# A selective-scan kernel: first and last chunk reordered, and identity transposes put into TensorE's gaps

## The edit

It has three parts. In the prologue, SyncE issues the first load of the second half of `u_stack` before a load of C, ScalarE spreads the first half of the first decays over the preparation, and VectorE makes the whole diagonal after the preparation. At the end, the last chunk's `post` leaves the slots and is written out: in three groups of tiles (two, one, one) with a bank each, the last product on VectorE where it was on POOL, the statistics' mean and variance of the single tiles by `bn_aggr`, the normalisations on VectorE, and three stores where there was one for each pair. And `keep_busy` has TensorE transpose the identity into an unused bank, before the first projection, between steps of the first preparation, and around the last sums.

```diff
--- before.py
+++ after.py
@@ -66,6 +66,7 @@
 STATS = {5: (0, 0), 9: (0, 1), 12: (1, 0), 15: (1, 1)}
 MEAN, SQUARES = slice(1, 6, 3), slice(2, 6, 3)
 LAST_SLOT = [6, 11, 14, UPC + 3]
+END = (slice(0, QT), slice(QT, QT + 1), slice(QT + 1, LT))
 
 
 class Chunk:
@@ -180,6 +181,9 @@
         stats = sb("stats", [P, LT // QT, QT * 3])
         rstd = sb("rstd", [P, LT])
         shift = sb("shift", [P, LT])
+        end_stats = sb("end_stats", [P, 6, 6])
+        end_moments = sb("end_moments", [P, 6, 2])
+        end_rstd = sb("end_rstd", [P, 6, 2])
 
         dbx = [pb(f"dbx{k}", [P, G // GB, GB, LS]) for k in range(2)]
         y = [pb(f"y{h}", [P, LT, P]) for h in range(H)]
@@ -191,7 +195,8 @@
             proj_ok b1_ok b2_ok b3_ok
             abs_z exp_z w_z ln_z rp_ok v_ok dtt_ok ut_ok u1_ok u2_ok u3_ok aarg_ok afirst_ok
             decay_ok decay0_ok scan_ok past_ok first_ok carry_ok dbx_ok prod_ok y_ok y_sum0 y_sum1
-            stats_ok lnv_ok rstd_ok shift_ok xn_ok xnt_ok out_ok""".split()
+            stats_ok lnv_ok rstd_ok shift_ok xn_ok xnt_ok out_ok
+            end_prod end_bn end_st end_ln end_rs end_xn end_tr end_xnt end_ffn end_out""".split()
         S = {n: sem(n) for n in names}
         c_in = [[sem(f"c_in{a}{b}") for b in range(NLS)] for a in range(NG)]
         xt_in = [sem("xt_in0"), sem("xt_in1")]
@@ -199,6 +204,22 @@
         u_first = [[sem(f"u_first{q}{part}") for part in range(PARTS)] for q in range(2)]
         u_out, u_in = [sem("u_out0"), sem("u_out1")], [sem("u_in0"), sem("u_in1")]
     
+        end, tail = Chunk(NCH), Chunk(NCH - 1)
+        spare = dbx[ring(end, 1, 2)][:, 0].rearrange("p g l -> p (g l)")
+        end_bank = [misc[0], misc[1], spare]
+        end_xnt_buf = [e_t[:, :, :].rearrange("p t d -> p (t d)").rearrange("p (h l) -> p h l", h=H),
+                       w_t[:, 0, :].rearrange("p (h l) -> p h l", h=H), w_t[:, 1, :].rearrange("p (h l) -> p h l", h=H)]
+
+        def end_tiles(g):
+
+            return range(END[g].start, END[g].stop)
+
+        def end_scalars(k, g, t):
+
+            m = 3 * k + g
+            mean = end_stats[:, m, 1 + 3 * t:2 + 3 * t] if g == 0 else end_moments[:, m, 0:1]
+            return mean, end_rstd[:, m, t:t + 1]
+
         block = ctx.enter_context(nc.Block())
 
 
@@ -344,16 +365,22 @@
             first_u_load(0, 2)
             first_u_save(1, 1)
             first_u_save(1, 2)
+            first_u_load(1, 0)
             c_load(first, 0, 1, None)
-            for part in range(PARTS):
-                first_u_load(1, part)
+            first_u_load(1, 1)
+            first_u_load(1, 2)
             for ng, ls in ((0, 2), (0, 3), (1, 0)):
                 c_load(first, ng, ls, None)
             sp.wait_ge(S["zero1_ok"], 1)
-            for i in range(NCH + 2):
+            for i in range(NCH):
                 for s in range(UPC):
                     slot(Chunk(i), s)
-            sp.wait_ge(S["stored"], 16 * 2 * NCH)
+            store(tail + -1, 1)
+            for g, done in ((0, 2), (1, 3), (2, 4)):
+                sp.wait_ge(S["end_out"], done)
+                sp.dma_start(out[rows(tail, len(end_tiles(g)) * P, END[g].start * P), :].rearrange("(t p) d -> p t d", p=P),
+                             xs[tail.par][:, END[g], :]).then_inc(S["stored"], 16)
+            sp.wait_ge(S["stored"], 16 * (2 * NCH + 1))
             sp.wait_ge(S["c_out"], 16 * NCH)
             sp.wait_ge(S["b_out"], 16 * NCH)
             for q in range(2):
@@ -429,16 +456,17 @@
             pool.wait_ge(S["aneg_ok"], 1)
             for s in range(UPC):
                 prep(first, s)
-            for i in range(NCH + 1):
-                for s in range(UPC if i < NCH else 4):
+            for i in range(NCH):
+                for s in range(UPC):
                     slot(Chunk(i), s)
+            slot(end, 1)
 
 
         @block.scalar
         def _(act):
-            def first_decays(steps):
-
-                for n in range(G):
+            def first_decays(steps, channels):
+
+                for n in channels:
                     nc.scalar.activation(decay[0][:, steps, n, 1:LS],
                                          dtt[0][:, 0, :].rearrange("p (s l) -> p s l", l=LS)[:, steps, 1:LS],
                                          ACT.Exp, scale=a_neg[:, 0, n:n + 1]).then_inc(S["decay0_ok"], 1)
@@ -674,17 +702,53 @@
                 act.wait_ge(S["proj_ps"], q + 1)
                 nc.scalar.activation(proj[:, q * QL:(q + 1) * QL], misc[q][0:PROJ, 0:QL], ACT.Identity,
                                      bias=proj_bias[:]).then_inc(S["proj_ok"], 1)
+            between = {7: range(0, 2), 9: range(2, 5), 10: range(5, G)}
             for s in range(1, UPC):
                 for place in range(2):
                     prep(first, s, place)
-            act.wait_ge(S["aneg_ok"], 1)
-            act.wait_ge(S["zero_ok"], 2)
+                if s == 7:
+                    act.wait_ge(S["aneg_ok"], 1)
+                    act.wait_ge(S["zero_ok"], 2)
+                if s in between:
+                    first_decays(slice(0, NLS // 2), between[s])
             act.wait_ge(S["dtt_ok"], 2)
-            for q in range(2):
-                first_decays(slice(q * NLS // 2, (q + 1) * NLS // 2))
-            for i in range(NCH + 2):
+            first_decays(slice(NLS // 2, NLS), range(G))
+            for i in range(NCH):
                 for s in range(UPC):
                     slot(Chunk(i), s)
+
+            def end_root(k, g):
+
+                m = 3 * k + g
+                act.wait_ge(S["end_st"], m + 1)
+                n = 2 if g == 0 else 1
+                var, scale = (end_stats[:, m, SQUARES], 1.0 / D) if g == 0 else (end_moments[:, m, 1:2], 1.0)
+                root = end_rstd[:, m, 0:n]
+                nc.scalar.activation(root, var, ACT.Ln, bias=eps_col[:], scale=scale).then_inc(S["end_ln"], 1)
+                act.wait_ge(S["end_ln"], m + 1)
+                nc.scalar.activation(root, root, ACT.Exp, scale=-0.5).then_inc(S["end_rs"], 1)
+
+            def end_xnt(g):
+
+                act.wait_ge(S["end_tr"], g + 1)
+                act.wait_ge(S["ffn_ps"], tail.times(LT))
+                n = P * len(end_tiles(g))
+                nc.scalar.activation(end_xnt_buf[g], end_bank[g][:, 0:H * n].rearrange("p (h l) -> p h l", h=H),
+                                     ACT.Copy).then_inc(S["end_xnt"], 1)
+
+            copy_y(tail, 0, slice(0, LT), LAST_SLOT[2])
+            copy_y(tail, 1, END[0], UPC - 1)
+            normalise_out(tail + -1, 1)
+            copy_y(tail, 1, END[1], UPC + 1)
+            end_root(0, 0)
+            copy_y(tail, 1, END[2], LAST_SLOT[3])
+            end_root(0, 1)
+            end_xnt(0)
+            end_root(0, 2)
+            end_xnt(1)
+            end_xnt(2)
+            for g in range(3):
+                end_root(1, g)
 
 
         @block.vector
@@ -862,24 +926,71 @@
                 last = nc.vector.tensor_tensor(own, own, ident[:], ALU.add)
             last.then_inc(S["tern_ok"], 1)
 
-            def first_diagonal(steps):
+            def first_diagonal():
 
                 dve.wait_ge(S["b0_in"], 16)
                 dve.wait_ge(S["mask_ok"], 3)
-                for l in steps:
+                for l in range(BL):
                     nc.vector.tensor_scalar(b_diag[0][:, :, l, :], b_rows_first[:], own_step[:, l:l + 1], None,
                                             ALU.mult).then_inc(S["b_first"], 1)
 
             for s in range(UPC):
                 for place in range(2):
                     prep(first, s, place)
-                if s == 5:
-                    first_diagonal(range(0, BL // 2))
-            first_diagonal(range(BL // 2, BL))
+            first_diagonal()
             add_past(first, 0)
-            for i in range(NCH + 2):
+            for i in range(NCH):
                 for s in range(UPC):
                     slot(Chunk(i), s)
+
+            def end_stats_of(k, g):
+
+                m = 3 * k + g
+                if k == 0:
+                    dve.wait_ge(y_sum[0], tail.times(1, 1))
+                    dve.wait_ge(y_sum[1], tail.times(2, 1 + g))
+                    rows = xs[tail.par][:, END[g], :]
+                else:
+                    dve.wait_ge(S["end_ffn"], g + 2)
+                    n = len(end_tiles(g))
+                    rows = end_bank[g][:, 0:n * D].rearrange("p (t d) -> p t d", t=n)
+                if g == 0:
+                    nc.vector.bn_stats(end_stats[:, m, :], rows.rearrange("p t d -> p d t")).then_inc(S["end_st"], 1)
+                else:
+                    nc.vector.bn_stats(end_stats[:, m, :], rows[:, 0, :]).then_inc(S["end_bn"], 1)
+                    dve.wait_ge(S["end_bn"], 2 * k + g)
+                    nc.vector.bn_aggr(end_moments[:, m, :], end_stats[:, m, :]).then_inc(S["end_st"], 1)
+
+            def end_norm(k, g):
+
+                dve.wait_ge(S["end_rs"], 3 * k + g + 1)
+                for t, tt in enumerate(end_tiles(g)):
```

(89 more changed lines are left out.)

## What the kernel has to compute

```python
proj = x @ x_proj_w.T + x_proj_b
dt_r, Bm, C = jnp.split(proj, [D_RANK, D_RANK + N], axis=-1)      # 64, 16, 16
dt = jax.nn.softplus(dt_r @ dt_proj_w.T + dt_proj_b)
A = -jnp.exp(A_log)
dA = jnp.exp(jnp.einsum('bld,dn->bldn', dt, A))
dBX = (dt * x)[..., None] * Bm[:, :, None, :]
# linear recurrence along l: h[l] = dA[l] * h[l-1] + dBX[l], written in the reference as a doubling loop
y = jnp.einsum('bldn,bln->bld', h, C)
x = _layernorm(x + y)
w_ternary = jnp.where(w > delta, 1.0, jnp.where(w < -delta, -1.0, 0.0))   # delta = 0.7 * mean(abs(w))
x = _layernorm(x + x @ (w_ternary * alpha).T + bias)
```

## The kernel as it stood

| what | value |
|---|---|
| time, median of 3 (lowest to highest) | 809.34 us (808.71 to 809.92) |
| the profiled execution: its time, its span | 807.23 us, 805.4 us |
| PE busy | 694.2 us (86%) |
| DVE busy | 734.7 us (91%) |
| ACT busy | 595.4 us (74%) |
| POOL busy | 683.7 us (85%) |
| granted TensorE clock, 100 to 700 us | 1.00 |
| granted TensorE clock, 783 to 787, 787 to 792, 792 to 796 us | 0.55, 0.50, 0.50 |
| granted TensorE clock, 36 to 48 us | 0.78 |
| DMA, 36 to 48 us | 294 GB/s, busy share 1.04 |

### Its profile

One profiled execution on the slowest core, in us unless ns is written; L12 is line 12 of the kernel. 1 busy time (PEld: TensorE's weight loads), 2 busy tenths in 40 slices (PEclk: granted clock), 3 DMA queues, 4 the chain that ended last, 5 costly groups with the idle time before them and its releaser, 6 DMA issues.

```text
span 805.4 us, 19510 instructions
## 1 busy us (share of the span) xinstructions
PE 694.2 (86%) x7206; PEld 609.3 (76%) x7206; DVE 734.7 (91%) x790; ACT 595.4 (74%) x1181; POOL 683.7 (85%) x574
## 2 busy tenths in 40 slices
PE   5488889798998979798897979899897989989885
PEld 3277788687887868787787868788786887878773
DVE  5569999999999999999999999999999999999981
ACT  4676688778788777878887777877877787787523
POOL 2159999898989989898989989899998999999980
PEclk9979999999999999999999999999999999999996
DMA  4868586684958667494956758596674858666100
GB/s 109 175 199 213 153 186 201 156 233 99 233 160 211 181 164 223 117 244 126 220 176 153 219 134 216 156 218 188 158 217 126 210 164 207 189 157 198 32 27 27
DMA packets 190019, 136.47 MB, mean 169 GB/s; under 512 B 84898, under 2 KB 169700, under 8 KB 189924
## 3 DMA queue, kind: packets, MB, share of 16 engines
q1 hardware_dynamic: 188962, 134.42, 62.8%
q10 hardware_dynamic: 962, 0.80, 0.3%
HBM read 111.59 MB, written 23.59 MB: 168 GB/s over the span
## 4 chain that ended last, share of the span: by engine, by line
POOL 74%; issue 21%; PE 2%; POOLq 1%; ACT 1%; DMA 1%; DVE 0%; SPq 0%; ACTq 0%; DVEq 0%
POOL states L423 65%; POOL past L391 7%; POOL a_first L406 2%; POOL carry L396 1%; PE misc L1044 1%; DMA w_proj<-in_xproj_t 1%; PE misc L1086 0%; POOLq L390 0%; POOLq L134 0%; PE misc L1030 0%; PE y L932 0%; PE misc L970 0%; POOLq L422 0%; ACT e_t L607 0%; PE misc L1042 0%
## 5 line engine op out<-in xcount | busy, mean ns | idle before, releaser
L423 POOL TENSOR_TENSOR states<-states,c_all 128x1024 f32<-128x1024 f32 x256 | 605.5, 2367 | 20.9 <-DVE states L724 2.1
L724 DVE TENSOR_TENSOR_SCAN states<-decay,dbx 128x1024 f32<-128x1024 f32 x256 | 583.4, 2280 | 21.3 <-ACT decay L455 8.9
L455 ACT ACTIVATE decay<-dtt,a_neg 128x508 f32<-128x508 f32 x504 | 327.4, 711 | 0.0
L904 PE MATMUL dbx<-b_diag,u_stack 128*128 128x64 bf16 x4096 | 273.5, 246 | 18.4 <-DVE states L724 15.4
L932 PE MATMUL y<-ident,states 128*128 128x128 f32 x2048 | 271.7, 276 | 9.5 <-POOL states L423 5.9
L904 PEld LDWEIGHTS dbx<-b_diag,u_stack 128*128 128x128 bf16 x4096 | 247.9, 122 | 36.9 <-DVE states L724 22.2
L932 PEld LDWEIGHTS y<-ident,states 128*128 128x128 f32 x2048 | 236.2, 143 | 37.1 <-POOL states L423 14.3
L391 POOL TENSOR_TENSOR past<-a_first,states 128x8 f32<-128x8 f32 x192 | 53.7, 279 | 55.6 <-DVE states L724 54.5
L1044 PE MATMUL misc<-w_ffn,e_t 128*128 128x256 f32 x256 | 74.3, 413 | 0.0
L496 ACT ACTIVATE u_parts<-misc 128x512 bf16<-128x512 f32 x32 | 19.1, 596 | 55.8 <-PE misc L979 55.8
L585 ACT ACTIVATE rstd<-stats,eps_col 128x2 f32<-128x2 f32 x64 | 18.7, 292 | 56.3 <-DVE stats L788 56.3
(11 more groups left out here) (75 smaller groups left out, 546.2 us busy)
## 6 DMA issues: line engine op xcount, KB each, us to landing
c_all<-c_scr SPq DMA_DIRECT2D x128, 512.0 KB, 4.9
u_stack<-u_scr SPq DMA_DIRECT2D x256, 128.0 KB, 3.7
u_scr<-u_parts SPq DMA_DIRECT2D x30, 384.0 KB, 4.4
out_y<-xs SPq DMA_DIRECT2D x32, 256.0 KB, 3.3
xt<-in_x_t SPq DMA_DIRECT2D x14, 512.0 KB, 5.1
b_diag<-b_scr SPq DMA_DIRECT2D x240, 8.0 KB
b_scr<-b_parts SPq DMA_DIRECT2D x16, 128.0 KB, 2.0
u_scr<-u_parts SPq DMA_DIRECT2D x6, 128.0 KB, 1.9
```

What stands on the lines that cost most here:

```text
L423: nc.gpsimd.tensor_tensor(h[:], h[:], c_all[:, g // H, ls], ALU.mult).then_inc(S["prod_ok"], 1)
L455: nc.scalar.activation(decay[g][:, :, j, 1:LS], dtt[c.par][:, h, :].rearrange("p (s l) -> p s l", l=LS)[:, :, 1:LS], ACT.Exp, scale=a_neg[ ...
L724: nc.vector.tensor_tensor_scan(out=states[r][:].rearrange("p g l -> p (g l)"), data0=decay[g][:, ls].rearrange("p g l -> p (g l)"), data1= ...
L904: last = nc.tensor.matmul(dbx[r][:, b, :, k * BL:(k + 1) * BL].rearrange("p g l -> p l g"), u_stack[c.par][:, blk, h * P:(h + 1) * P], b_d ...
```

## Forecast, written ahead of the run

The prediction took single chains of waits at fill and drain to set the time, the steady part being unchanged. It summed 809.3 - 8 (end) - 3.5 (prologue) = 797.8 us, range 794.5 to 802.

## Measured

The edit saved 1.3% of the run time.

The kernel with the change took 799.07 us, the median of four runs (798.22 to 801.39); the kernel before took 809.63 us beside it (808.71 to 810.48). The ratio is 0.9874, 95% interval [0.9851, 0.9898]: 10.2 us faster, between 8.3 and 12.1. The spans of the profiled executions are 8.3 us apart, 805.4 and 797.1 us.

A forecast was written before the change was run, and what follows sets the result against it.

The forecast's parts named there:

- 8 from the end: Drain: the last normalisation, which ended at 802.86, was counted at about 795, taking 8 us off the end.
- 3.5 from the prologue: Pipeline fill: of 4.5 us gained by earlier u, earlier loads and faster early matmuls, 3.5 us counted as kept.
- 1.1 to the product on VectorE: Drain: the last product, on POOL from 783.65 to 786.00, would take about 1.3 us on DVE, saving 1.1.
- 2.9 to the clock: Drain: a busy TensorE gives back 0.9 us in the last eight transposes, some 2 in later transposes and feed-forward matmuls.
- some 4 to the overlap: Drain: three tile groups with own banks overlap, and only one tile waits for the last product: some 4 us more.
- the second half lands 4 earlier if the bandwidth holds: Prologue: the second half of u_stack, which the third fill at 42.02 waits for, would arrive 4 us earlier.
- The first fill: Prologue: starting at 32.66 and taking 1.89 us before, it would start near 28.5 and take about 1.1.
- The faster early matmuls: Prologue: faster matmuls ahead of the first fill would add 1 to 2 us to the gain.
- The rival: Prologue and last products: without a held clock, each block of 18 inserted transposes costs double; about 811 us, slower 0.02.

## Looking back

### Why the prediction was right at the end and wrong in the prologue

**The main cause.** The gain is made at the end of the kernel: the new order of the drain lets a scan go ahead of a small operation, keeps TensorE at full speed, and shortens the chain behind the last scan. With the end's part of the change alone and the old prologue it took 798.4 us against 808.3, ratio 0.9888; the whole change took 799.1 against 809.6, ratio 0.9874. In the traces, 9.0 us go from the start of the last scan but two to the end. The prediction was 797.8 us, as 8 from the end and 3.5 from the prologue; the end gave 1 more than that and the prologue nothing. The two misses point opposite ways, so part of how near the sum came is luck.

**What the 9.0 us are made of.**

| part | us | where it is read |
|---|---|---|
| the last scan but one goes ahead of a small VectorE operation | 1.6 | start to start of the two scans, 4.98 before, 3.36 after |
| TensorE at full speed | 3.8 | from the last scan's start to the end of the span, 24.1 in the old order and 20.3 with identity transposes put into its gaps |
| the last product on VectorE | 1.0 | last scan's start to the start of the last eight transposes, 4.77 before, 3.80 after |
| tiles in three groups, normalisations on VectorE, the last store | 2.6 | what is left of the 7.4 from the last scan's start |

The first part showed in every trace: 4.98 in each kernel with the old end, 3.36 or 3.37 in each with the new. The second is a run of its own: with identity transposes in the old end's gaps and nothing else the kernel took 802.95 us against 807.90, ratio 0.9942. It prices the clock in the old order; what a slow TensorE would cost in the new one was not measured. The third is read from traces: the product itself ended 1.2 us sooner (4.72 before, 3.55 after), but the transposes behind it then waited for a copy on ScalarE. The fourth is a remainder, and no run isolates it.

**The end, predicted 8 us.** The prediction gave 1.1 to the product on VectorE (it took 1.23 us where POOL took 2.35, and 1.0 came off the chain), 2.9 to the clock (3.8 measured) and some 4 to the overlap (1.6 and 2.6). In the size of its terms it was near, and 1 us short in all. It had not seen that 1.6 of this comes from one operation of 128x2 elements standing in front of a scan.

**What holds the clock, missed.** The prediction put the clock's gain down to the identity transposes. With those of the end taken out of the whole change, the kernel took 797.9 us and the eight last transposes 1.07 us, as with them, and the granted clock read 1.00 from 779 to 792 us. The new order does it; which of its edits are needed, no run separates. The last scan but one starts sooner and so does the product behind it, and TensorE, without the inserted transposes, is idle for 2.26 us there where it was idle for 3.84. Before, the granted clock read 0.55 behind that gap and 0.50 until 796 us, the lower of its two levels (1.2 GHz); after it read 1.00 (2.4 GHz) until 796 us. By the Trainium skill, "TensorE: Matmul & The Clock Gate", section "HAM oscillation — how this bites in real kernels", a wait between bursts of matmuls lets the clock fall again, and restructuring the loop keeps it up; the traces agree, with 1.97 us behind the long gap and 1.07 behind the short one. The transposes did work where the gaps are long: put into the old end's, they gave 4.7 us.

**The prologue, predicted 3.5 us, measured none.** With the prologue's part alone the kernel took 808.65 us against 808.32, ratio 1.0003 [0.9987, 1.0019]. The step that failed is "the second half lands 4 earlier if the bandwidth holds". u was ready 6.7 us sooner, and the first scan started near 33 where it had been 34.8. But the eight loads of the second half of `u_stack` were issued only 1.6 to 2.2 us sooner (30.28 to 35.95, before 32.43 to 37.53), and they landed no sooner: the third fill waits for them, and started at 42.42 (40.7 to 41.4 in three other kernels with the same order of loads) against 42.02. In the kernel after, 512 KB of C were issued at 32.16, ahead of the last five loads of u, and the DMA engines' share was 0.93 to 1.18 from 34 to 42 us. With that load of C put behind the loads of u, the third fill started at 38.97, the third scan and the last but two came 1.2 to 4.1 us sooner than in those four kernels (2.9 on average at the last but two), and the kernel took 794.5 us against 807.9, ratio 0.9844. By the Trainium skill, "DMA: Bandwidth & Descriptors", section "Queues, rings and completion order", each DMA engine works off one queue's descriptors in the order in which they were put in; this agrees, since only the place of one load in SyncE's order was changed and the fill started at 38.97 where it had been 40.7 to 42.4.

**The other steps of the prologue.** The first fill was expected at 28.5 us with a length of 1.1 and came at 31.0 with 1.9. The last two loads of the first half went out from 26.4, 2.9 us sooner, but the fill that waits for them started 4.6 us behind that, where it had been 3.3. The faster early matmuls (2.17 us for the first projection where it was 3.72) were real and reached no scan: without the identity transposes of the prologue the kernel took 797.7 us. The third fill itself took 1.89 us, with the granted clock at 0.50, where it had taken 1.31; without those transposes it took 1.07. That is 0.6 us of the 1.0 by which the third scan came later than before (47.80 against 46.82); what brought the clock down there is not settled.

**The rival** that the inserted transposes stand in the way of real work and make the kernel slower did not come true either. With those of the prologue left out the kernel took 797.7 us (ratio 0.9880) and with those of the end left out 797.9 (0.9875), where the whole change has 0.9874: neither was a gain or a loss that the runs can tell from none.

### What to carry to other kernels

Where the steady part is rigid (here 726.3 to 727.5 us from the third scan to the last but two, in all eight kernels), only the fill and the drain can be shortened, and what one gains there shows whole at the end; so follow one marker (here the n-th scan) through both traces. Before filling TensorE's gaps, look at why the gap is there: with one small operation moved behind a scan the gap was 1.6 us shorter, and in the new order the clock stayed up without filler. No run moved that operation alone. In a prologue, once data are made sooner, look at what the same DMA queue carries ahead of the transfer that the next step waits for; moving one load of 512 KB gave some 3 us, where the rest of the prologue's rework gave none that could be measured. No run moved that load in the old prologue.

### What the runs showed of the hardware

- A VectorE operation on 128x2 elements, with two SBUF inputs, took 1.01 to 1.25 us beside a POOL product at the end of the kernels and 0.13 to 0.16 without one. In the kernel before, the POOL product ends at 778.47 and the shift at 778.50, and a later pair at 786.00 and 786.01. In the old end with identity transposes in its gaps they end at 778.10 and 778.12:

```profile
775.75 2.35 POOL L423 TENSOR_TENSOR states<-states,c_all 128x1024 f32<-128x1024 f32 x1
...
777.11 1.01 DVE L799 SCALAR_TENSOR_TENSOR shift<-stats,rstd 128x2 f32<-128x2 f32 x1 [0.60 <-ACT rstd L587]
```

  A scan, which reads one input from PSUM, ran beside POOL at 2.28 us throughout. The Trainium skill says this in "SBUF — State Buffer", section "SBUF: two separate sides": a VectorE operation with two SBUF inputs and a GpSimd operation that reads SBUF lock each other out for the whole instruction. The traces agree to 0.03 us.
- The granted clock of the records and the matmuls' pace can differ. In the kernel before it read 1.00 from 32 to 34 us while the sixteen matmuls of the first fill took 1.89 us; in the kernel after it read 0.50 there and they took 1.89 as well; at 36.00 in the kernel before they took 1.06. A duration beside the clock is the safer reading.
